# Two-layer decoder on eight cores: joins and solves on TensorE taken in turn, or finished one by one

**Profiler page.** The page is one execution under the profiler, slowest core; times in us unless marked ns, Lnnn a source line. Parts: engine busy times, 40 slices in busy tenths (PEclk is TensorE's granted clock), DMA queues, the critical chain, the costliest instruction groups (busy, mean ns, idle before and its releaser), DMA issues.

```text
span 365.9 us, 7261 instructions; the slowest of 8 cores (357.9 to 365.9 us)
## 1 busy us (share of the span) xinstructions
PE 312.0 (85%) x2829; PEld 233.3 (64%) x2829; DVE 265.4 (73%) x689; ACT 191.8 (52%) x421; POOL 115.3 (32%) x108
## 2 busy tenths in 40 slices
PE   0887888799999989999077599989988989999994
PEld 0525765688888854444024245678878976689994
DVE  4599889865657676839999997999413389963746
ACT  1478574276535317478247279762793236555230
POOL 2000037784864110499302400008302260121400
PEclk9999999699999999999659699995895599999999
DMA  6345647320000000000010000000000000000001
GB/s 153 92 132 139 203 118 174 121 66 3 1 2 3 0 0 1 0 2 0 0 41 2 3 0 4 2 2 0 4 2 2 2 1 2 1 2 2 3 0 30
DMA packets 11118, 12.01 MB, mean 33 GB/s; under 512 B 3350, under 2 KB 8774, under 8 KB 11084
## 3 DMA queue, kind: packets, MB, share of 16 engines
q1 hardware_dynamic: 10364, 11.22, 11.3%
q10 hardware_dynamic: 720, 0.33, 0.3%
HBM read 11.27 MB, written 0.27 MB: 32 GB/s over the span
## 4 chain that ended last, share of the span: by engine, by line
PE 50%; DVE 27%; ACT 9%; DMA 4%; issue 4%; SPq 3%; POOL 2%; DVEq 0%; ACTq 0%
PE ps L599 7%; PE ps L875 5%; DVE delta_x L1360 5%; DVE delta_prod L1350 4%; PE ps L984 4%; PE ps L1578 4%; DMA quant_n<-in_L_ffn_shared_w 4%; DVE quantised_w L1714 3%; PE ps L1587 3%; SPq L156 3%; ACT delta_nb L1072 2%; DVE all_lanes L1156 2%; PE ps L886 1%; PE ps L898 1%; PE ps L224 1%
## 5 line engine op out<-in xcount | busy, mean ns | idle before, releaser
L200 POOL TENSOR_TENSOR rstd<-spread,minus_half 128x1 f32<-128x1 f32 x24 | 13.2, 557 | 104.7 <-DVE spread L193 104.7
L875 PE MATMUL ps<-delta_wv,delta_xT 128*128 128x512 f32 x64 | 31.4, 641 | 4.1 <-DVE all_lanes L1156 3.7
L1131 POOL TENSOR_TENSOR delta_norm<-delta_norm,minus_half 128x8 f32<-128x8 f32 x8 | 13.3, 1663 | 67.2 <-DVE delta_norm L1183 67.1
L1156 DVE TENSOR_TENSOR all_lanes<-ps,all_lanes 128x512 f32<-128x512 f32 x32 | 20.1, 682 | 7.2 <-POOL all_lanes L1124 7.0
L875 PEld LDWEIGHTS ps<-delta_wv,delta_xT 128*128 128x128 f32 x64 | 12.8, 205 | 19.7 <-issue 15.5
L984 PE MATMUL ps<-all_lanes 128*128 128x64 f32 x128 | 21.4, 338 | 2.4 <-ACT all_lanes L1089 2.4
L1360 DVE TENSOR_TENSOR delta_x<-delta_x,delta_prod 128x30 f32<-128x30 f32 (+14 forms) x60 | 21.4, 357 | 1.8
L1350 DVE TENSOR_TENSOR delta_prod<-delta_x 128x30 f32<-128x30 f32 (+14 forms) x60 | 21.4, 356 | 1.8
L984 PEld LDWEIGHTS ps<-all_lanes 128*128 128x128 f32 x128 | 20.6, 252 | 3.1 <-ACT all_lanes L1089 2.8
L1124 POOL TENSOR_TENSOR all_lanes<-all_lanes,delta_beta 128x1024 f32<-128x1024 f32 x8 | 15.3, 1923 | 23.0 <-ACT all_lanes L1043 23.0
L1116 POOL TENSOR_TENSOR all_lanes<-delta_upto,delta_gl 128x512 f32<-128x512 f32 x16 | 16.1, 1039 | 14.7 <-DVE delta_beta L1237 14.7
(11 more groups left out here) (302 smaller groups left out, 861.3 us busy)
## 6 DMA issues: line engine op xcount, KB each, us to landing
delta_wv<-in_L_attn_conv SPq DMA_DIRECT2D x4, 512.0 KB, 6.1
quant_n<-in_L_ffn_expert_w SPq DMA_DIRECT2D x1, 1024.0 KB, 6.6
early_context_wkv<-in_L_xattn_Wkv SPq DMA_DIRECT2D x1, 512.0 KB, 4.8
routed_w<-in_L_ffn_w1T SPq DMA_DIRECT2D x1, 512.0 KB, 4.6
routed_w<-in_L_ffn_w3T SPq DMA_DIRECT2D x1, 512.0 KB, 3.6
routed_w<-in_L_ffn_w2T SPq DMA_DIRECT2D x1, 512.0 KB, 4.4
early_delta_raw<-in_L_attn_WqkvT SPq DMA_DIRECT2D x2, 256.0 KB, 3.4
delta_wz<-in_L_attn_WzT SPq DMA_DIRECT2D x1, 512.0 KB, 3.6
```

Source lines behind the costliest of these rows:

```text
L875: mm = nc.tensor.matmul(bank(T, b, h), D_.xT[:, b, k:k + 128], D_.wv[:, k, 512 * h:512 * h + 512], start=(k == 0), stop=(k == 3))
L1156: mm = nc.vector.tensor_tensor(by_key_head(out[h][:, b, :, :])[:, :, r, :, :], product, by_key_head(D_.gd[h][:, b, :, :])[:, :, r, :, :], ...
```

**Timings so far.**

| | before |
|---|---|
| median of 3 executions | 370.14 us (369.82 to 371.59) |
| profiled execution, device time | 367.73 us |
| its span on the slowest core | 365.9 us (cores: 357.9 to 365.9) |
| PE busy | 312.0 us (85%) |
| DVE busy | 265.4 us (73%) |
| ACT busy | 191.8 us (52%) |
| POOL busy | 115.3 us (32%) |
| chain that ended last | PE 50%, DVE 27%, ACT 9% |

**Computes.**

```python
def step(Sst, inp):
    q_t, k_t, v_t, g_t, b_t = inp
    Sst = Sst * jnp.exp(g_t)[..., None, None]
    kv = jnp.einsum('bhkv,bhk->bhv', Sst, k_t)
    delta = (v_t - kv) * b_t[..., None]
    Sst = Sst + k_t[..., None] * delta[..., None, :]
    o = jnp.einsum('bhkv,bhk->bhv', Sst, q_t)
    return (Sst, o)
...
_, o = jax.lax.scan(step, S0, xs)
h_ = o * jax.nn.silu(z)
h_ = h_ * jax.lax.rsqrt(jnp.mean(h_ * h_, axis=-1, keepdims=True) + EPS) * norm_weight
```

**Modification.** The number of steps that are taken in turn is cut to one at most, so each join or solve step issues all its matmuls before the next step begins. The order of the steps, the instructions, the waits and the semaphores stay the same; where a second step's waits used to stand behind the first matmuls of the step ahead of it, they now stand behind its last.

```diff
@@ -1810,7 +1810,7 @@
     order = [next(chains[key]) for key in MERGE[engine]]
     while order:
-        count = side_by_side(order) if engine == "tensor" else 0
+        count = min(side_by_side(order), 1) if engine == "tensor" else 0
         if count:
             active = [steps[label](*b) for steps, label, b in order[:count]]
             while active:
                 active = [step for step in active if next(step, "ended") != "ended"]
```

**Outcome.** Run time stayed within half a per cent, up by 0.47%.

Over 20 executions each, the kernel went from a median of 370.34 us to 372.08 us; the ratio is 1.0047, with a 95% interval of 1.0027 to 1.0067. It is slower, but by a third of what was forecast. The profiled execution took 372.7 us.

What follows compares the result with a forecast made beforehand. VectorE's inverse was taken to set the pace until about 244 us, then mostly TensorE from 246 us, with ScalarE copies. About 2.5 us plus about 3 us gave 5.5 us, from 370.1 to 375.6; predicted 375.5 us, range 372 to 379.5.

Steps and rivals of the forecast that it cites:

- Two solve steps in turn take as long as one: TensorE's solve steps: two taken in turn take 1.08 us together, against 1.07 us for a solve alone.
- a second solve is added whole: TensorE, six solve pairs, one triple, three join pairs: 8 x 1.07 + 3 x 0.62 = 10.4 us more at full clock.
- About 2.5 us of it stay in the first half: First half: VectorE's late taking of results hides the first pairs; the last pair before the 246.44 us output counts; 2.5 us.
- About 3 us stay in the second half: Second half: ScalarE's slack hides joins and part of a pair; the triple and pair before the 280.25 us output add 3 us.
- The clock stays as the profile of before has it: Joins and solves: the triple and last pair lie in slices of granted clock 0.5, where they cost more; no separate size given.
- The named rival: Before 276 us a denser TensorE idles less, full clock holds, some 8 us return, ending near 367 us; faster by over 0.5%: 0.07.

**Why the prediction was wrong.**

The change finishes join and solve steps one by one that TensorE had taken in turn. I forecast 375.5 us (372 to 379.5); the median was 372.08 us. The direction was right and the size three times too large (1.7 us measured, 5.4 forecast). The direction was in part luck: the terms that the forecast left out, both of the clock, nearly cancelled the one that it had (on the slowest core of the kernel before, 5.0 us lost and 7.6 us won back, beside 2.8 us of longer steps).

**The main cause of the outcome** is that the steps cost less than forecast and TensorE's clock moved by far more than the steps did, in both directions. The first half of the joins and solves (the first eight heads, from TensorE's first carry step to its first output projection) went from 29.3 to 35.8 us, medians of the eight cores, with none over 29.7 us before and none under 35.2 after. With TensorE's waits for ScalarE before the output steps filled with matmuls, the clock held there, and one by one the steps cost 1.5 us over steps in turn (29.8 against 28.3 us, both filled and at full clock). So 1.5 us of the 6.5 are the steps, and 5.0 us the clock: a stretch of 17.1 to 20.5 us at half clock that begins at 245 to 253 us on every core, where five of eight had 6.8 or 10.2 us of it before. In the second half (from there to the first step of the next stage) the change took a late low stretch away, of 17.1 us from 276 us, which two of eight cores had before and which made their second half 41.0 us long where the others took 33.4 (median of six); after, all take 34.5 to 35.0. On a core with that late fall the gain and the loss cancel (70.4 and 70.6 us before, 70.3 to 70.5 after; by the terms, 1.5 and 1.3 us of steps and 5.0 us of clock against 7.6 us of clock won back); on a core without it the change costs 7.7 us (62.7 to 70.4). The time is that of the slowest core, and before, 23 of 26 executions had at least one core with a long span (over 365.2 us, where most are near 360.8), while after the change all eight cores of the traced execution are long and the last to start sets the end. So the median over cores rose by 7.0 us (361.2 to 368.2), the slowest core's median by 0.9 us (369.4 to 370.3), and the kernel's time by 1.7 us. The halves alone show the two signs: with only the first eight heads finished one by one the kernel took 379.5 us, with only the second eight 367.0 us, beside 371.5 us of the kernel before (medians of 5, 10 and 19 executions).

Point by point:

- *Two solve steps in turn take as long as one, 1.08 us.* Right, and read from the trace. The Trainium skill says in TensorEngine Tiling (Array Packing), Key Properties, that tiles operate independently of one another, and this trace agrees, with 1.08 us for the two against 1.07 us for one.
- *Finished one by one, a second solve is added whole, 1.07 us, and a second join 0.62 us, 10.4 us in all.* This term was mis-sized. A pair takes 1.82 us, so it adds 0.74 us: the next step, on another part of the array, has its first three records among the last three of the step ahead. The pair of joins added 0.3 us (first solve to first carry: 1.9 us before, 2.2 us after). Eight times 0.74 and three times 0.3 is 6.8 us of TensorE's time, an estimate, not 10.4.
- *About 2.5 us of it stay in the first half, VectorE hiding the rest.* Right in kind and too large: 1.5 us at equal clock.
- *About 3 us stay in the second half.* Too large: 1.3 us (33.4 to 34.7 on cores at full clock), as ScalarE was 9.6 of 10 us busy up to 275 us and TensorE had waits to fill. The two terms with their measured sizes make 2.8 us instead of 5.5.
- *The clock stays as the profile of before has it.* **This is the step that failed.** The sum took the low slices of one core's page as fixed, and had the last steps cost more for standing in them. The page is that of the slowest core, and its low stretch at 276 us is what made it the slowest; six others didn't have it. Worth 7.6 us there (41.0 less 33.4), it vanished, and the shorter one ahead of it (10.2 us from 249 us on this core, none on three others) became one of 17.1 to 20.5 us on all eight, which cost 5.0 us.
- *The named rival: a denser TensorE idles less before 276 us, the clock holds, and some 8 us come back.* Its outcome came, with a chance of 0.07 given to it, and 7.6 us came back on the two cores: TensorE's busy time from 265 to 285 us rose from 17.3 us on core 0 of the kernel before (8.53 and 8.80) to 19.3 us (9.28 and 10.00) with the second eight heads alone one by one, and none of the eight traced cores had the late fall. That the smaller idle time is the cause is likely and not shown: core 7 of the kernel before idled more (8.70 and 8.20 us busy) and its clock held. It didn't make the kernel faster, because the first half lost about as much to the clock at the same time.

What stays open: why the clock falls in the first half when TensorE is busier than before. With the change PE is 9.3 us busy in the 10 us before that fall, on all eight cores; in the kernel before it is 8.3 of 10 us busy from 245 to 255 us both on core 0, whose clock fell there, and on core 7, whose clock held. The waits before the output steps are needed for the longer fall, since filling them removes it, yet the kernel before has such waits too (0.71, 0.98 and 0.68 us) with falls of 0 to 10.2 us. So neither the busy share nor the waits alone foretell a core's clock. Which other property of the serial steps brings it (longer stretches on a quarter of the array, or how the waits are spaced) wasn't told apart. Nor was it shown whether the late fall comes from TensorE's waits in the second half: with the steps in turn and these waits filled none of eight traced cores had it, but in two of four executions one core still took 372.1 or 374.1 us, and with the steps in turn and the waits before all output steps filled instead, two of eight cores fell for 23.9 us.

**What to carry to other kernels.**

When the time is that of the slowest of several cores, compare the cores of one trace by stages before pricing a change: a stage that takes 41 us on two cores and 33 us on six is not one number, and what the two lose may be hidden in what another change gives. Here a TensorE stretch with waits of under a microsecond stood at full clock on some cores and at half on others, and a change in how small steps are ordered moved the clock by more than it moved the work (5.0 and 7.6 us against 2.8). Taking small steps on different parts of the array in turn saved about 6.8 us of TensorE's time (an estimate from one pair of each kind) and 2.8 us of the two halves at full clock; what it did to the clock decided whether it paid, so try it half by half: one by one in the second half alone gave 367.0 against 371.5 us.

**What the runs showed of the hardware.**

- In two kernels with TensorE's waits filled, some cores had a much longer low stretch. With the whole change and the waits before the output steps filled, one core of eight stayed at half clock for 51.2 us and took 388.9 us; with small matmuls as filling, two of eight stayed there for 58.0 us and took 391.1 us, and all four executions had such cores (two to five of eight at 390.4 to 393.9 us). TensorE was 20.00 of 20 us busy in that time. Core 2 of that kernel:

```profile
275.00:295.00 20.00, 20.00 (x244) 19.18 (x244) 3.25 (x6) 8.36 (x20) 0.00 (x0) 0.50 0.01 2
```

  The Trainium skill warns in TensorE: Matmul & The Clock Gate (Seeing it yourself) that the clock's records in a trace have been observed to be unreliable, and that the clock has been seen stuck low for over 50 us. Here the records are borne out: the core's span was 391.1 us beside 360.5 to 367.6 us on the six without.
- A low clock cost little where another engine set the pace: in the kernel before, 7.2 us at half clock before the end of the first half gave 29.4 us on core 0, against 28.1 us on core 5 with 3.1 us of it. After the change, low stretches of 17.1 to 20.5 us cost that half 4.4 to 5.7 us (35.8 against 31.4 us with the waits filled on cores that also had a short fall of 3.4 us, 35.2 to 35.4 against 29.8 us on the others).
- TensorE's steps on different parts of the array overlapped here even when they were issued one after the other, the first three records of the next among the last three of the one ahead: 1.82 us for two steps of 1.07 us.
